# One message pass of every second batch read from the raw adjacency, in a graph network kernel: with a last aggregation in three parts, moved layers, matmuls at the start and adjacency loads of one chunk

## The chip, the cores and the metric

The kernel runs on one core of a Trainium2 chip, as one program. The metric is the device time of one execution in microseconds (us), lower is better. The kernel before takes 730.47 us, the median of three runs (729.5 to 731.51). The profile is of one further execution, of 730.89 us.

## The reference

Eight graphs of 1024 nodes with 64 features each pass through four graph networks. After each network the result is added to its input and normalised over the features. Everything is float32. `A` below is one graph's 1024 x 1024 adjacency matrix.

```python
x = ln(x + tanh(concat([x, A @ x]) @ W1 + b1) @ W2 + b2)
x = ln(x + (A @ (x @ W)) + b)
h = x @ W_embed
for i in range(3):
    h = relu(A @ (h @ Wl[i] + bl[i]))
x = ln(x + (h @ W_proj + b_proj) * mask)
h = x
for i in range(3):
    h = relu(A @ (h @ Wi[i] + bi[i]))
x = ln(x + (h @ Wout + bout) * mask)        # ln: (x - mean) / sqrt(var + 1e-5)
```

The edge branch of the first network does not reach the output and is not computed. There are eight products with `A` per graph, and they are nearly all of the work.

## The kernel before

**Names.** A product with `A` is an aggregation, numbered `k` = 0 to 7. Batches are worked on in four pairs `u`; in a pair `s` = 0 and `s` = 1 alternate: (0,0), (0,1), (1,0), (1,1), ... (7,1). While TensorE runs the aggregation of one batch, ScalarE, VectorE and GpSimd bring the other batch from its finished aggregation to its next operand. A chunk is 128 of the 1024 nodes; the adjacency of a batch is eight chunks of 128 x 1024 in the tile `raw`, of which there is one for both batches. A slot is two chunks.

**Two forms of aggregation.** Aggregation 0 multiplies float32 `x_in` with float32 `raw` (`aggregate_x`, L861): 16 matmuls with a stationary tile of 128 x 64, and each of them stands in the trace as two records. The two halves of the nodes go to different rows of the result. The others (`aggregate`, L891) work with rounded parts: `a_hi` is the adjacency rounded to a shorter float (ScalarE, L423), `a_lo` what is left over (VectorE, L577), each 128 x 2048 elements for a slot. The features are split in the same way into a rounded part (ScalarE, L479) and a remainder (VectorE, L583), in the tile `stat`, or `xstat` for k = 2 and 5. For k = 0, 1, 2, 5 an aggregation has 32 matmuls, otherwise 48, each with 512 columns. (1,1) first runs all its products with `a_hi` and then all with `a_lo`, since `a_lo` of that batch is still being made.

**Layers inside an aggregation.** After an aggregation ScalarE copies the result to `work` (L453), and TensorE multiplies it by the layer's weights. That is placed inside the next batch's aggregation, after so many of its matmuls; `DENSE_AT` holds the two places, and `stage` runs them. A layer to 64 features is `narrow_layer` (L770), and for k = 0 `paired_layer` (L808), which takes both node halves from different rows of `work`.

**Normalisation.** `norm` on VectorE adds the residual (L642), sums squares (L648), takes the reciprocal (L669), scales (L672) and makes the remainder of the next operand (L583); ScalarE squares (L468), takes the root (L473) and rounds (L479). Each engine works through its instructions in the written order. After the norm of (0,1) VectorE makes the last slots of `a_lo` of batch 1, and only then comes the norm of (1,0).

**Loads.** SyncE issues one DMA for a slot of `raw`, 1 MB. For the first batch nothing holds them back. A slot of the next batch waits until TensorE's aggregation 0 has read the slot, and until VectorE has made its `a_lo`.

**The end.** (7,1) is one aggregation in two halves of 512 columns, then its layer, its norm over two halves and one store of 256 KB.

Of the kernel before, what the change touches and what calls it, by code (L numbers as in the profile page):

```python
# [7 lines left out]
P = 128  # L8
B, N, D, HID = 8, 1024, 64, 128
CH = N // P  # L10
# [43 lines left out]
DENSE_AT |= {(0, 0): (4, 6), (0, 1): (5, 12), (7, 1): (6, 6), (1, 0): (5, 16), (1, 1): (5, 16)}  # L54
# [5 lines left out]
DENSE_OF = {0: 0, 1: 4, 4: 8, 7: 12}  # L60
N_DENSE = 16
# [4 lines left out]
NARROW_K = (0, 1, 2, 5)  # L66
SUMMED_K = (2, 5)
ORDER = [(k, s) for k in range(8) for s in range(2)]

FILLS = [(k, s) for k in (2, 5) for s in range(2)]  # L70

def graph_networks(nc: bass.Bass, x, x_feat, adj_t, mask, weights, whole, biases, out):
    with ExitStack() as ctx:
# [67 lines left out]
        raw_loaded = sems("raw_loaded", SLOTS)  # L141
# [31 lines left out]
        power_set = sem("power_set")  # L173
        ln_rstd = sems("ln_rstd", 2)
# [11 lines left out]
        def n_stat(k, h, u):  # L186
            return u * 14 + (2 * (k - 1) + h + 1)
# [17 lines left out]
        def n_dense(k, h, u):  # L205
            return u * N_DENSE + DENSE_OF[k] + 2 * (h + 1)

# [23 lines left out]

        def per_node(a, h=None):
# [12 lines left out]
        def stat_lo(s, k, h):  # L245
# [3 lines left out]
            return stat[s][:, h * HC:(h + 1) * HC, w:2 * w]  # L249

# [15 lines left out]
        def _(sp):  # L266
            def load_raw(s, u, slots=range(SLOTS)):
                b = batch(s, u)
                empty = s == 0 and begins(u)
                for j in slots:  # L270
                    if not empty:
# [3 lines left out]
                        else:  # L275
                            sp.wait_ge(agg_done[1 - s], n_agg(0, 1, u if s == 1 else u - 1))
                        sp.wait_ge(a_lo_ready[j], b)
                    sp.dma_start(raw[:, 2 * j:2 * j + 2, :], adj_t[b, :, 2 * j:2 * j + 2, :]).then_inc(raw_loaded[j], 16)

            def load_x(s, u):  # L280
                if not begins(u):

                    sp.wait_ge(x_centered[s], u)
                    sp.wait_ge(agg_done[s], n_agg(0, 1, u - 1))
                sp.dma_start(x_in[s][:], x[batch(s, u)]).then_inc(x_loaded[s], 16)
# [10 lines left out]
            def load_mask(s, u):  # L296
# [3 lines left out]
                sp.dma_start(mk[s][:], mask[batch(s, u)]).then_inc(mask_loaded[s], 16)  # L300

# [18 lines left out]
            def pair(u, more):  # L320
# [11 lines left out]
                store(1, u)  # L332
                if more:
                    load_mask(1, u + 1)
# [3 lines left out]
            sp.wait_ge(out_stored, 16 * B)  # L338

        @block.gpsimd  # L340
        def _(pool):
# [23 lines left out]
            def residual(s, u, k):  # L365
# [14 lines left out]
                pool.wait_ge(stat_ready[s], n_stat(k + 1, 1, u))  # L380
                term = per_feature("gcn") if k == 0 else spare[:]
                nc.gpsimd.tensor_tensor(xn[s][:], xn[s][:], term, ALU.add).then_inc(xb_ready[s], 1)  # L382
# [28 lines left out]
        def _(act):  # L411
            def split_adj(s, u, freed, slots=range(SLOTS)):

                b = batch(s, u)
                for j in slots:
                    act.wait_ge(raw_loaded[j], (b + 1) * 16)
# [32 lines left out]
            def take_aggregate(k, s, u, halves=range(2)):  # L449

                for h in halves:
                    act.wait_ge(agg_done[s], n_agg(k, h, u))
                    nc.scalar.activation(work[s][:, cols(h)], agg[s][:, cols(h)],  # L453
                                         ACT.Copy if k == 1 else ACT.Relu).then_inc(work_ready[s], 1)

# [25 lines left out]
            def norm(k, s, u):  # L481
# [8 lines left out]
                if k < 7:  # L490
# [33 lines left out]
            def pair(u, more):  # L524
# [37 lines left out]
                else:  # L562
                    for s in range(2):
                        finish(7, s, u)
                        norm(7, s, u)
# [5 lines left out]
        def _(dve):  # L571
# [8 lines left out]
            def split_stat(s, u, k, source, h):  # L580

                dve.wait_ge(stat_hi_ready[s], n_stat(k, h, u))
# [50 lines left out]
            def add_residual(k, s, u):  # L633

                dve.wait_ge(xb_ready[s], n_residual(k, u))
                for h in range(2):
# [3 lines left out]
                    else:  # L640
                        dve.wait_ge(node_done[s], n_dense(k, 1 if k == 0 else h, u))
                        nc.vector.tensor_tensor(y(s, h), network_out(k, s, h), half_of(xn[s], h), ALU.add).then_inc(y_done[s], 1)  # L642
# [32 lines left out]
            def norm(k, s, u):  # L675
# [3 lines left out]
                if k < 7:  # L679
                    for h in range(2):  # L680
                        split_stat(s, u, k + 1, features_of(xn[s], k + 1, h), h)

# [10 lines left out]

            nc.vector.memset(ln_q[0][:], 0.0).then_inc(y_masked, 3)
# [29 lines left out]
            def pair(u, more):  # L724
                if not begins(u):
                    split_adj(1, u, range(1, 2))
                norm(0, 1, u)
                split_adj(1, u, range(1 if begins(u) else 2, SLOTS))
                for k, s in ORDER[2:-2]:
# [12 lines left out]
                else:  # L742
                    for s in range(2):
                        norm(7, s, u)
# [5 lines left out]
        def _(pe):  # L750
# [64 lines left out]
            def first_dense(k, s, u):  # L815
# [7 lines left out]
                for h in range(2):  # L823
# [7 lines left out]
                    else:  # L831
# [152 lines left out]
```

## Time and profile before

| | |
|---|---|
| median of three runs | 730.47 us |
| the profiled execution | 730.89 us |
| its span, first to last instruction | 729.1 us |
| TensorE matmul busy | 708.1 us, 97% |
| VectorE, ScalarE, GpSimd busy | 313.6, 278.6, 107.5 us |
| mean granted TensorE clock | 0.994 |
| aggregation L891, all forms | 2304 matmuls |
| aggregation 0, L861 | 256 records, 60.8 us |
| loads of `raw` | 32 DMAs of 1 MB, median 5.8 us to landing |

The busy time of TensorE holds overlapping records, so it does not say how close the engine is to its peak. The starts of its instructions say more: an aggregation matmul of 512 columns follows the last after 0.227 us where nothing holds it. The span is divided into the opening (up to about 30 us), four pairs of about 176 us each that overlap at their seams, and the end.

### The profile page before, as it was taken

The page shows a single profiled execution, that of the slowest core. Times are in us where ns is not written, and L with a number is a line of the kernel's source. Part 1 is how long each engine was busy: PE and PEld are TensorE (multiplying, and loading weights), DVE is VectorE, ACT ScalarE, POOL GpSimd, SP SyncE. Part 2 cuts the span into 40 slices and gives each one's busy share as a digit, 9 for nine tenths or more (in the row PEclk, how much of TensorE's full clock was granted, in tenths as well). Part 3 has the DMA queues.
Part 4 walks back from the last instruction along what each step waited for, and adds up shares of the span by engine and source line. Part 5 has one row for each costly group of instructions (what it writes and reads, how often), then busy time and mean ns, then how long its engine had stood idle before and what let it go on. Part 6 is the DMA issues. An engine that isn't in the chain of part 4 may idle for free.

```text
span 729.1 us, 9904 instructions
## 1 busy us (share of the span) xinstructions
PE 708.1 (97%) x4196; PEld 548.5 (75%) x4196; DVE 313.6 (43%) x532; ACT 278.6 (38%) x460; POOL 107.5 (15%) x113
## 2 busy tenths in 40 slices
PE   6889999999999999999999999999999999999996
PEld 1358888888557888888766788888855788888885
DVE  5674222522777221441567532232276743134213
ACT  5543322523455421441455432243255543125212
POOL 0351001000325100100035400100023520010000
PEclk9998999999999999999999999999999999999999
DMA  9850000000536000000153400000034000000000
GB/s 347 295 202 16 0 1 1 1 1 0 206 103 242 1 1 1 1 0 1 62 200 131 160 1 1 0 1 1 1 116 145 17 0 1 1 1 1 1 0 30
DMA packets 10108, 41.70 MB, mean 57 GB/s; under 512 B 2384, under 2 KB 2512, under 8 KB 5968
## 3 DMA queue, kind: packets, MB, share of 16 engines
q1 hardware_dynamic: 10064, 41.06, 15.7%
q8 instruction: 33, 0.54, 0.3%
q14 instruction: 11, 0.09, 0.0%
HBM read 38.96 MB, written 2.10 MB: 56 GB/s over the span
## 4 chain that ended last, share of the span: by engine, by line
PE 87%; DVE 6%; DMA 3%; ACT 2%; POOL 1%; issue 1%; SPq 0%; DVEq 0%
PE agg L891 67%; PE agg L861 6%; PE agg L783 4%; PE den L783 4%; DVE a_lo L577 3%; DMA raw<-adj_t 3%; PE den L770 3%; PE den L757 2%; POOL ln_d L362 1%; PE den L796 1%; DVE ln_q L648 1%; PE agg L808 1%; ACT work L468 1%; DVE work L642 0%; DVE xn L672 0%
## 5 line engine op out<-in xcount | busy, mean ns | idle before, releaser
L891 PE MATMUL agg<-a_hi,stat 128*128 128x512 f32 x1152 | 362.1, 394 | 0.8 <-DVE stat L583 0.8
L891 PEld LDWEIGHTS agg<-a_hi,stat 128*128 128x128 f32 x1152 | 212.8, 188 | 53.5 <-issue 8.1
L891 PE MATMUL agg<-a_lo,stat 128*128 128x512 f32 x640 | 240.3, 390 | 1.0 <-DVE a_lo L577 1.0
L891 PEld LDWEIGHTS agg<-a_lo,stat 128*128 128x128 f32 x640 | 120.1, 188 | 29.4 <-issue 3.2
L453 ACT ACTIVATE work<-agg 128x512 f32<-128x512 f32 x80 | 46.8, 596 | 181.6 <-PE agg L891 181.6
L891 PE MATMUL agg<-a_hi,xstat 128*128 128x512 f32 x256 | 102.0, 398 | 3.1 <-DVE xstat L583 3.1
L891 PE MATMUL agg<-a_lo,xstat 128*128 128x512 f32 x256 | 102.0, 398 | 0.0
L577 DVE TENSOR_TENSOR a_lo<-raw,a_hi 128x2048 fp32r<-128x2048 f32 x32 | 79.7, 2510 | 24.8 <-ACT a_hi L423 24.6
L600 DVE TENSOR_TENSOR work<-den,bias 128x512 f32<-128x512 f32 x32 | 22.2, 693 | 142.1 <-PE den L783 142.1
L511 ACT ACTIVATE stat<-work 128x512 fp32r<-128x512 f32 x64 | 40.5, 633 | 87.9 <-DVE work L600 87.9
L861 PE MATMUL agg<-raw,x_in 128*64 128x512 f32 x256 | 60.8, 617 | 9.6 <-DMA raw<-adj_t 9.6
L423 ACT ACTIVATE a_hi<-raw 128x2048 fp32r<-128x2048 f32 x32 | 60.6, 1902 | 9.0 <-DMA raw<-adj_t 6.5
L382 POOL TENSOR_TENSOR xn<-xn,spare 128x512 f32<-128x512 f32 x16 | 20.6, 1290 | 292.8 <-DVE xstat L583 292.8
L891 PEld LDWEIGHTS agg<-a_hi,xstat 128*128 128x128 f32 x256 | 48.8, 191 | 14.8 <-DVE xstat L583 4.8
L891 PEld LDWEIGHTS agg<-a_lo,xstat 128*128 128x128 f32 x256 | 48.8, 190 | 10.0
L468 ACT ACTIVATE work<-work 128x256 f32<-128x256 f32 x64 | 24.3, 418 | 83.4 <-DVE work L639 42.3
L613 DVE TENSOR_TENSOR work<-den,mk 128x256 f32<-128x256 f32 x32 | 12.9, 423 | 89.7 <-PE den L770 89.7
L600 DVE TENSOR_TENSOR work<-agg,bias 128x512 f32<-128x512 f32 x32 | 22.2, 692 | 65.1 <-PE agg L783 65.1
L861 PEld LDWEIGHTS agg<-raw,x_in 128*64 128x64 f32 x256 | 17.7, 141 | 42.9 <-issue 37.6
L583 DVE TENSOR_TENSOR stat<-work,stat 128x512 fp32r<-128x512 f32 x64 | 44.0, 687 | 3.3
L358 POOL TENSOR_TENSOR ln_d<-ln_q,eps 128x4 f32<-128x4 f32 x28 | 5.7, 202 | 225.7 <-DVE ln_q L648 223.9
L590 DVE TENSOR_TENSOR feat_mix<-agg,feat_hi 64x512 fp32r<-64x512 f32 x32 | 21.8, 681 | 35.4 <-ACT feat_hi L444 35.1
(63 smaller groups left out, 552.6 us busy)
## 6 DMA issues: line engine op xcount, KB each, us to landing
raw<-adj_t SPq DMA_DIRECT2D x32, 1024.0 KB, 5.8
x_in<-x SPq DMA_DIRECT2D x8, 256.0 KB, 6.0
node_in<-x_feat SPq DMA_DIRECT2D x16, 128.0 KB, 6.1
out<-spare SPq DMA_DIRECT2D x8, 256.0 KB, 2.0
w_whole<-whole SPq DMA_DIRECT2D x1, 352.0 KB, 10.1
bias<-biases SPq DMA_DIRECT2D x1, 352.0 KB, 10.4
work<-weights SPq DMA_DIRECT2D x1, 320.0 KB, 11.2
mk<-mask SPq DMA_DIRECT2D x8, 4.0 KB, 7.2
```

Source lines behind the costliest of these rows:

```text
L423: nc.scalar.activation(a_hi[s][:, 2 * j:2 * j + 2], raw[:, 2 * j:2 * j + 2], ACT.Copy).then_inc(a_hi_ready[j], 1)
L453: nc.scalar.activation(work[s][:, cols(h)], agg[s][:, cols(h)], ACT.Copy if k == 1 else ACT.Relu).then_inc(work_ready[s], 1)
L468: nc.scalar.activation(sq(s, h), y(s, h), ACT.Square, scale=D ** -0.5).then_inc(ln_squared[s], 1)
L511: nc.scalar.activation(stat_hi(s, k + 1, h), node_form(work[s], h), ACT.Copy).then_inc(stat_hi_ready[s], 1)
L577: nc.vector.tensor_tensor(a_lo[s][:, 2 * j:2 * j + 2], raw[:, 2 * j:2 * j + 2], a_hi[s][:, 2 * j:2 * j + 2].bitcast(F32), ALU.subtract).th ...
L583: nc.vector.tensor_tensor(stat_lo(s, k, h), source, stat_hi(s, k, h).bitcast(F32), ALU.subtract).then_inc(stat_ready[s], 1)
L590: nc.vector.tensor_tensor(feat_mix[rows(0), cols(h)], agg[s][rows(0), cols(h)], feat_hi[rows(0), cols(h)].bitcast(F32), ALU.subtract).then ...
L600: nc.vector.tensor_tensor(node_form(work[s], h), node_form(source, h), b_all, ALU.add).then_inc(msg_biased[s], 1)
L770: ins = nc.tensor.matmul(target[rows(part), out_at:out_at + D], work[s][:, nodes_at:nodes_at + D], w_whole[:, at:at + D], start=True, stop ...
L783: ins = nc.tensor.matmul(target[:, out_at:out_at + width], work[s][:, c * P:(c + 1) * P], w_whole[:, at:at + width], start=True, stop=True)
L861: ins = nc.tensor.matmul(agg[s][rows(h), 0:HALF], x_in[s][:, c, :], raw[:, c, cols(h)], start=(c == 0), stop=(c == CH - 1))
L891: ins = nc.tensor.matmul(agg[s][:, cols(h)], stationary[:, c, at], src[s][:, c, cols(h)], start=(c == 0 and i == 0), stop=(c == CH - 1 and ...
```

## The change

- `ON_RAW`: the aggregation (1,1) is done like aggregation 0, as float32 `xn` times float32 `raw` (`aggregate_xn`, 16 matmuls). So the operand of (1,1) is no longer rounded and split, its result is copied by one ScalarE instruction and its layer is `paired_layer`. The residual with its bias goes to `x_in[1]`, since `xn[1]` is being read. The load of `raw` for the next pair and of `x_in[1]` wait for it.
- VectorE makes the slots 1, 2 and 3 of batch 1's `a_lo` one at a time: after the norm of (0,1), of (1,0) and of (1,1).
- `DENSE_AT`: the layers of (1,0), (1,1), (4,0), (4,1) have other places.
- The last aggregation is done in three parts of 4, 2 and 2 chunks of nodes, each with its copy, layer, norm and store.
- Five matmuls on zeros (`spare`) stand ahead of TensorE's first aggregation.
- Each chunk of `raw` has a DMA (512 KB) and a semaphore of its own; aggregation 0 waits for chunks, ScalarE's rounding still for both chunks of a slot.

```diff
-DENSE_AT |= {(0, 0): (4, 6), (0, 1): (5, 12), (7, 1): (6, 6), (1, 0): (5, 16), (1, 1): (5, 16)}
+DENSE_AT |= {(0, 0): (4, 6), (0, 1): (5, 12), (7, 1): (6, 6), (1, 0): (4, 4), (1, 1): (6, 6), (4, 0): (8, 8), (4, 1): (8, 8)}
...
+ON_RAW = ((0, 0), (0, 1), (1, 1))
+PARTS = [(0, HC), (HC, HC + 2), (HC + 2, CH)]
...
+                        if s == 0:
+                            sp.wait_ge(agg_done[1], n_agg(1, 1, u - 1))
                         sp.wait_ge(a_lo_ready[j], b)
-                    sp.dma_start(raw[:, 2 * j:2 * j + 2, :], adj_t[b, :, 2 * j:2 * j + 2, :]).then_inc(raw_loaded[j], 16)
+                    for c in (2 * j, 2 * j + 1):
+                        sp.dma_start(raw[:, c, :], adj_t[b, :, c, :]).then_inc(raw_loaded[c], 16)
...
+                if (k + 1, s) in ON_RAW:
+                    pool.wait_ge(ln_scaled[s], n_node(k, 1, u))
+                else:
+                    pool.wait_ge(stat_ready[s], n_stat(k + 1, s, 1, u))
...
+                if (k, s) in ON_RAW:
+                    act.wait_ge(agg_done[s], n_agg(k, 1, u))
+                    nc.scalar.activation(work[s][:, 0:HALF], agg[s][:, 0:HALF], ACT.Copy).then_inc(work_ready[s], 2)
+                    return
...
+                    finish(7, 0, u)
+                    norm(7, 0, u)
+                    act.wait_ge(ln_scaled[0], n_node(7, 1, u))
+                    last_refill(u, 0)
+                    last_refill(u, 1)
+                    last_norm(u, 0)
+                    last_norm(u, 1)
+                    last_refill(u, 2)
+                    last_norm(u, 2)
...
+            nc.vector.memset(spare[:], 0.0).then_inc(idle_set, 1)
...
-                if not begins(u):
-                    split_adj(1, u, range(1, 2))
                 norm(0, 1, u)
-                split_adj(1, u, range(1 if begins(u) else 2, SLOTS))
-                for k, s in ORDER[2:-2]:
+                split_adj(1, u, range(1, 2))
+                norm(1, 0, u)
+                split_adj(1, u, range(2, 3))
+                norm(1, 1, u)
+                split_adj(1, u, range(3, SLOTS))
+                for k, s in ORDER[4:-2]:
                     finish(k, s, u)
...
+                if k == 1 and (k, s) in ON_RAW:
+                    pe.wait_ge(work_ready[s], n_work(k, 1, u))
+                    for half in paired_layer(den[s], s, NODE_W[k]):
+                        half.then_inc(node_done[s], 1)
...
+            def aggregate_xn(s, u, start, stop):
+                for n in list(range(CH * 2))[start:stop]:
+                    c, h = divmod(n, 2)
+                    if c % HC == 0 and h == 0:
+                        pe.wait_ge(ln_scaled[s], n_node(0, c // HC, u))
+                    ins = nc.tensor.matmul(agg[s][rows(h), 0:HALF], xn[s][:, c, :], raw[:, c, cols(h)],
+                                           start=(c == 0), stop=(c == CH - 1))
+                    if c == CH - 1:
+                        ins.then_inc(agg_done[s], 1)
...
+            for _ in range(5):
+                nc.tensor.matmul(den[1][:, 0:4 * D], spare[:, 0:2, :], spare[:, 0:4, :], start=True, stop=True)
...
-                    stage(7, 1, u, 7, 0, u)
-                    first_dense(7, 1, u)
+                    last_aggregate(u, 0, 0, 6)
+                    first_dense(7, 0, u)
+                    last_aggregate(u, 0, 6, None)
+                    last_aggregate(u, 1, 0, 10)
+                    last_dense(u, 0)
+                    last_aggregate(u, 1, 10, None)
+                    last_aggregate(u, 2, 0, 8)
+                    last_dense(u, 1)
+                    last_aggregate(u, 2, 8, None)
+                    last_dense(u, 2)
```

TensorE's queue in the first pair, from the end of (1,0) to the first layer inside (2,0), before:

```order
L891 MATMUL agg<-a_lo,stat 128x512
L891 MATMUL agg<-a_hi,stat 128x512 x5
L770 MATMUL den<-w_whole,work 64x64 x16
L891 MATMUL agg<-a_hi,stat 128x512 x11
L891 MATMUL agg<-a_lo,stat 128x512 x16
L891 MATMUL agg<-a_hi,xstat 128x512
```

The same place in the changed kernel (L991 is the aggregation on rounded parts, L963 the one on `raw`, L855 `narrow_layer`):

```order
L991 MATMUL agg<-a_lo,stat 128x512
L963 MATMUL agg<-raw,xn 64x512 x4
L855 MATMUL den<-w_whole,work 64x64 x16
L963 MATMUL agg<-raw,xn 64x512 x12
L991 MATMUL agg<-a_hi,xstat 128x512
```

Of (1,1), 32 matmuls on rounded parts have become 16 on `raw`, and the layer of (1,0) stands after four of them.

VectorE's queue in the first pair from the norm of (0,1) to the norm of (1,1), before (L577 is `a_lo`, L642 the residual, L672 the scaling, L583 the remainder):

```order
L642 TENSOR_TENSOR work<-agg,xn 128x256 x2
L648 TENSOR_REDUCE ln_q<-work 128x4 x2
L672 TENSOR_TENSOR xn<-work,ln_d 128x256 x2
L583 TENSOR_TENSOR stat<-xn,stat 128x4x64 x2
L577 TENSOR_TENSOR a_lo<-raw,a_hi 128x2048 x3
L642 TENSOR_TENSOR work<-den,xn 128x256 x2
L648 TENSOR_REDUCE ln_q<-work 128x4 x2
L669 RECIPROCAL ln_d<-ln_d 128x4 x2
L672 TENSOR_TENSOR xn<-work,ln_d 128x256 x2
L583 TENSOR_TENSOR xstat<-xn,xstat 128x4x63 x2
L642 TENSOR_TENSOR work<-den,xn 128x256 x2
```

The same stretch in the changed kernel (L637 is `a_lo`, L702 the residual, L732 the scaling, L643 the remainder):

```order
L702 TENSOR_TENSOR work<-agg,xn 128x256 x2
L708 TENSOR_REDUCE ln_q<-work 128x4 x2
L732 TENSOR_TENSOR xn<-work,ln_d 128x256 x2
L637 TENSOR_TENSOR a_lo<-raw,a_hi 128x2048
L702 TENSOR_TENSOR work<-den,xn 128x256 x2
L708 TENSOR_REDUCE ln_q<-work 128x4 x2
L729 RECIPROCAL ln_d<-ln_d 128x4 x2
L732 TENSOR_TENSOR xn<-work,ln_d 128x256 x2
L643 TENSOR_TENSOR xstat<-xn,xstat 128x4x63 x2
L637 TENSOR_TENSOR a_lo<-raw,a_hi 128x2048
L702 TENSOR_TENSOR work<-den,x_in 128x256 x2
```

One `a_lo` instead of three stands ahead of the norm of (1,0), and the remainder L583 of (1,1)'s operand is gone; the other two `a_lo` follow the norms of (1,0) and of (1,1).

## Rows read from the trace of the kernel before

**Rows 1.** The page: share of the span in the chain that ended last, by engine.

```profile
PE 87%; DVE 6%; DMA 3%; ACT 2%; POOL 1%; issue 1%; SPq 0%; DVEq 0%
```

**Rows 2.** Waits of TensorE: who waited for whom, us in total, times, longest.

```profile
PE agg L861 <- DMA raw<-adj_t: 9.6, 4, 6.3
PE agg L891 <- DVE xstat L583: 3.1, 4, 2.1
...
PE agg L891 <- DVE stat L583: 0.8, 4, 0.2
```

**Rows 3.** Timeline of the opening: start, us, engine, line, operation, count [idle before].

```profile
7.99 0.26 PEld L861 LDWEIGHTS agg<-raw,x_in 128*64 128x64 f32 x2 [0.59 <-issue]
...
12.07 0.15 PEld L861 LDWEIGHTS agg<-raw,x_in 128*64 128x64 f32 x2 [0.27 <-issue]
...
14.18 1.91 ACT L423 ACTIVATE a_hi<-raw 128x2048 fp32r<-128x2048 f32 x1 [1.07 <-DMA raw<-adj_t]
...
16.16 1.21 ACT L433 ACTIVATE node_in<-agg 64x512 f32<-64x512 f32 x2
...
27.64 0.99 DVE L583 TENSOR_TENSOR stat<-xn,stat 128x256 fp32r<-128x256 f32 x2
...
28.47 1.94 PE L861 MATMUL agg<-raw,x_in 128*64 128x512 f32 x8 [1.95 <-DMA raw<-adj_t]
```

**Rows 4.** Loads: stretch, its length, clock, DMA share, GB/s; DMA issues of the page.

```profile
15.00:30.00 15.00, 1.00 1.01 377
...
out<-spare SPq DMA_DIRECT2D x8, 256.0 KB, 2.0
```

**Rows 5.** Timeline of the first pair, end of (1,0) to (2,0).

```profile
39.65 0.39 PE L891 MATMUL agg<-a_lo,stat 128*128 128x512 f32 x1
...
40.23 1.45 PE L891 MATMUL agg<-a_hi,stat 128*128 128x512 f32 x5 [0.20 <-DVE stat L583]
40.67 8.44 DVE L577 TENSOR_TENSOR a_lo<-raw,a_hi 128x2048 fp32r<-128x2048 f32 x3
...
52.49 0.79 PE L891 MATMUL agg<-a_hi,xstat 128*128 128x512 f32 x1 [2.13 <-DVE xstat L583]
...
60.57 0.60 ACT L444 ACTIVATE feat_hi<-agg 128x512 fp32r<-128x512 f32 x1 [0.63 <-PE agg L891]
```

**Rows 6.** Timeline of the second pair, end of (0,1) to (2,0).

```profile
211.86 0.50 PE L891 MATMUL agg<-a_hi,stat 128*128 128x512 f32 x1
...
221.75 1.43 PE L891 MATMUL agg<-a_hi,stat 128*128 128x512 f32 x5 [0.20 <-DVE stat L583]
222.19 5.38 DVE L577 TENSOR_TENSOR a_lo<-raw,a_hi 128x2048 fp32r<-128x2048 f32 x2
...
227.50 0.74 DVE L642 TENSOR_TENSOR work<-den,xn 128x256 f32<-128x256 f32 x2
...
230.48 0.76 DVE L583 TENSOR_TENSOR xstat<-xn,xstat 128x252 fp32r<-128x252 f32 x2
...
230.95 0.50 PE L891 MATMUL agg<-a_hi,xstat 128*128 128x512 f32 x1 [0.33 <-DVE xstat L583]
...
236.41 0.58 ACT L444 ACTIVATE feat_hi<-agg 128x512 fp32r<-128x512 f32 x1
```

**Rows 7.** Chain in order of time: a layer, the start of (0,1), the last matmuls.

```profile
89.14 1.78 PE den L783 x16
...
203.97 2.73 PE agg L861 x12
...
712.29 9.76 PE agg L891 x42
```

**Rows 8.** TensorE's groups by shape: the narrow and the paired layer.

```profile
L770 PE MATMUL den<-w_whole,work 128*64 128x64 f32 x768 | 28.4, 228 | 0.1
...
L808 PE MATMUL agg<-w_whole,work 64*64 64x64 f32 x256 | 5.6, 224 | 0.0
```

**Rows 9.** Timeline of the end: the last scaling.

```profile
725.93 0.73 DVE L672 TENSOR_TENSOR spare<-work,ln_d 128x256 f32<-128x256 f32 x2
```

More of the change, by code:

```diff
@@ L249, in stat_lo, with biased @@
             return stat[s][:, h * HC:(h + 1) * HC, w:2 * w]
+        def biased(s, k):
+            return x_in[s] if (k, s) == (1, 1) else xn[s]
         def chunks(h):
@@ L300, in load_mask, with store_parts @@
                 sp.dma_start(mk[s][:], mask[batch(s, u)]).then_inc(mask_loaded[s], 16)
+            def store_parts(u):
+                for p, (c0, c1) in enumerate(PARTS):
+                    sp.wait_ge(ln_scaled[1], n_node(7, 0, u) + p)
+                    sp.dma_start(out[batch(1, u), :, c0:c1, :], spare[:, c0:c1, :]).then_inc(out_stored, 16)
             def store(s, u):
@@ L489, in norm @@
                         root(k, s, u, h)
-                if k < 7:
+                if k < 7 and (k + 1, s) not in ON_RAW:
                     for h in range(2):
@@ L742, in pair @@
                 else:
-                    for s in range(2):
-                        norm(7, s, u)
+                    norm(7, 0, u)
+                    dve.wait_ge(ln_scaled[0], n_node(7, 1, u))
+                    for p in range(len(PARTS)):
+                        last_norm(u, p)
             for u in range(PAIRS):
@@ L830, in first_dense @@
                         node_layer(den[s], s, MSG_W[k], HID, h).then_inc(msg_done[s], 1)
-                    else:
+                    elif (k, s) not in ON_RAW:
                         pe.wait_ge(work_ready[s], n_work(k, h, u))
@@ L871, in aggregate @@
                     aggregate_x(s, u, start, stop)
+                    return
+                if (k, s) in ON_RAW:
+                    aggregate_xn(s, u, start, stop)
                     return
@@ L897, in aggregate, with last_aggregate, last_dense @@
                         ins.then_inc(a_freed[s], 1)
+            def last_aggregate(u, p, start, stop):
+                c0, c1 = PARTS[p]
+                terms = [(a_hi, slice(0, P)), (a_hi, slice(P, 2 * P)), (a_lo, slice(0, P))]
+                steps = [(c, i) for c in range(CH) for i in range(len(terms))]
+                for c, i in steps[start:stop]:
+                    if p == 0 and c % HC == 0 and i == 0:
+                        pe.wait_ge(stat_ready[1], n_stat(7, 1, c // HC, u))
+                    src, at = terms[i]
+                    ins = nc.tensor.matmul(last_agg(p), stat[1][:, c, at], src[1][:, c, c0 * P:c1 * P],
+                                           start=(c == 0 and i == 0), stop=(c == CH - 1 and i == len(terms) - 1))
+                    if c == CH - 1 and i == len(terms) - 1:
+                        ins.then_inc(agg_done[1], 1)
+            def last_dense(u, p):
+                at = WHOLE_COL[NODE_W[7]]
+                pe.wait_ge(work_ready[1], n_work(7, 0, u) + p)
+                for i, c in enumerate(range(*PARTS[p])):
+                    for part in range(2):
+                        nodes_at = c * P + part * D
+                        ins = nc.tensor.matmul(last_den(p)[rows(part), i * D:(i + 1) * D], work[1][:, nodes_at:nodes_at + D],
+                                               w_whole[:, at:at + D], start=True, stop=True)
+                        if c == PARTS[p][1] - 1:
+                            ins.then_inc(node_done[1], 1)
             def stage(k, s, u, k0, s0, u0):
```

89 lines of the change are left out of this document (62 added, 27 removed).

## The prediction, made before the changed kernel ran

> **What bounds the kernel now.** I read the chain of waits first. TensorE is 87% of it and nothing else over 6% [rows 1]: what the change takes off TensorE's queue counts in full, and what it takes off another engine counts only where TensorE waits. So the list of TensorE's waits comes next. It is short: 9.6 us on loads of `raw`, all in the opening, 3.1 us on `xstat` and 0.8 us on `stat`, each four times, once a pair [rows 2]. A wait's own length is not all it costs, so third come the timelines, where I compare starts of the same stage in the first pair and in the second.
>
> - First pair: (1,1) starts at 40.23 and (2,0) at 52.49, 12.26 us. The first half of (2,0) is done when ScalarE takes it at 60.57, 8.08 us later [rows 5].
> - Second pair: (1,1) from 221.75 to 230.95, 9.20 us; the first half of (2,0) to 236.41, 5.46 us [rows 6].
>
> The first pair loses 3.06 + 2.62 = 5.68 us. The reader sees why in rows 5: VectorE makes three slots of `a_lo` in one go, 8.44 us from 40.67, with the norm of (1,0) behind them, so `xstat` comes late and TensorE waits 2.13 us. The second 2.62 us is the clock: after this thin stretch the first matmul of (2,0) has a record of 0.79 us against 0.50 in the second pair, the lower of the two levels.
>
> **The change, part by part** (against the profiled execution, span 729.1).
>
> *(1,1) on `raw`.* The trace of before has the same pass: (0,1) of the second pair runs from 203.97 to 211.86, 7.89 us, with a narrow layer inside it [rows 6, 7], which is what (1,1) will be. Against 9.20 us that is 1.31 us a pair. 0.33 of it is the wait on `xstat`, which must not come back.
>
> *The seam (1,0) to (1,1).* The first matmul of (1,1) starts 0.58 us after the last of (1,0) [rows 5] where 0.227 is the rhythm, because it waits for the remainder. That remainder is gone; the pass needs only the scaled `xn`, made before it. 0.35 us a pair.
>
> *Layer of (1,1).* A narrow layer costs 28.4 us / 24 = 1.18, a paired one 5.6 / 8 = 0.70 [rows 8]: 0.48 us a pair.
>
> *Four pairs.* 4 x (1.31 + 0.35 + 0.48) = 8.6 us. *First pair's excess:* with one `a_lo` ahead of the norm instead of three, all 5.7 us, if no new wait appears.
>
> *What is late next.* Count from the start of (1,1) in a middle pair. VectorE makes slot 1 in 5.38 / 2 = 2.7 us [rows 6]. The layer of (1,0) ends near 2.9 (four matmuls 1.7, then 1.18). From the residual to the end of `xstat` before took 227.50 to 231.24, 3.74 us [rows 6], so `xstat` is ready at about 6.7, and TensorE wants it at 7.9: 1.2 us of slack. VectorE then makes slot 2, to 9.4. The layer of (1,1) ends at about 7.9 + 1.4 + 0.7 = 10.0, its norm at 13.8, slot 3 at 16.5, and the two differences for (2,0)'s lift (0.7 us each, as estimated from the scalings of like width) at about 17.9. TensorE wants them from 7.9 + 7.3 + 0.7 + eight matmuls = 17.7. That is even, so I charge 0.1 us a pair, +0.4. Bounds: 0, and 1.0 a pair if VectorE's `a_lo` is slowed beside GpSimd more than here.
>
> *Loads for the next pair* now start after (1,1), some 14 us later than before, for data needed over 100 us later. The later `a_lo` slots of batch 1 are needed by (2,1) only. Both are covered, and without that cover a slot would cost about 3 us.
>
> *Loads in pieces.* In the opening DMA runs at 377 GB/s with a share of 1.01 [rows 4]: bytes bind, and the bytes do not change. What changes is TensorE's work after the last landing. The last slot of (0,1) lands at 28.47 and leaves 1.94 us of matmuls [rows 3]; by chunks 0.97 us are left: -1.0. The operand of (1,0) is ready at 28.63 [rows 3], so it does not take the wait over. In (0,0) the same gain is hidden: ScalarE rounds the last slot from 14.18 to 16.09 and takes the result at 16.16 [rows 3]. Bounds: -1.9 if pieces also land earlier, and on the other side the slow rival below. The DMA page of the Trainium skill ("DMA: Bandwidth & Descriptors", section "Measured") asks for 1 MiB or more a DMA and would price halving at a fixed cost of about 2 us for each of 16 pieces. The trace speaks against adding such costs up here, since the share of 1.01 shows that they overlap.
>
> *Matmuls on zeros.* Before, two records of weights come every 0.85 us at 7.99 and every 0.42 us at 12.07 [rows 3]: TensorE starts at 1.2 GHz and is at 2.4 GHz by 12 us. The zeros move that forward, but the pass is paced by landings and ends with the last one: 0. Their end, near 6 us, is about when the first chunk can start. "TensorE: Matmul & The Clock Gate" of the Trainium skill, section "Part 1: The HAM clock gate", says that activity releases the throttle, so it would have them save about half of those cold microseconds, 2 us; by rows 3 the saving has nowhere to go.
>
> *Layers of (4,0) and (4,1)* two matmuls later: 0, bounds 0 and +0.5 in a pair.
>
> *The end.* Before, the last aggregation ends at 722.05 (712.29 + 9.76) [rows 7] and the last scaling at 726.66 [rows 9], 4.6 us. After, 24 matmuls of 512 columns become 48 of 256. The rhythm of 512 is 9.76 / 42 = 0.232 us; a matmul of 128 columns with its weights comes every 1.78 / 16 = 0.111 us [rows 7]. So one of 256 takes between 0.111 and 0.232; I take 0.12, since the 128-wide weights get through at 0.111. That is 5.8 for 5.6 us, +0.2. The layers of six chunks, 0.9 us, now stand ahead of the end: aggregation done at about 723.1. The chain behind it has quarter-width operations, 3.0 us by halving the shares that go with width, and ScalarE reaches the last copy about 0.5 us late, since it does both earlier norms first. Scaling done near 726.6, and a store a quarter as large: -0.3. Bounds: -1.5, and +5.5 if 256 columns take as long as 512.
>
> **Sum.** -8.6 - 5.7 + 0.4 - 1.0 - 0.3 = -15.2, span 713.9. The profiled execution had 1.8 us beyond its span and lay 0.4 above the median of the runs: 715.7, or 715.3 against the median. I say 715.4.
>
> **Rivals.**
> - *A wait takes the old one's place.* If VectorE is late for (2,0) or for its lift by 1 us in each pair, 4 us come back, and with a lower clock behind it once 2 more: 719 to 722. For it: the even count at 17.7. Against it: 1.2 us of slack at `xstat`. 0.14.
> - *The end gets longer,* at 0.188 us a matmul, the length of a weight load's record: 48 x 0.068 = 3.3 us, 718.7. Against it: 0.111 in rows 7. 0.08.
> - *The clock falls in the opening.* With pieces and a warm engine, TensorE is idle between landings. The low clock cost 2.62 us after 52 us; here it would cost 3 to 6: 718 to 721. 0.06.
> - *Slower.* Pieces land one after another. A store of 256 KB alone takes 2.0 us [rows 4], of which 0.7 are bytes at 377 GB/s, so 1.3 are fixed. Sixteen pieces of 1.3 + 1.4 us are 43 us, the other 1.8 MB of the opening 5 more: the opening ends at 49 instead of 28.5, +20.5, less the 14.2 of the rest: 737. It decides above 14 us of lost opening: the 10.3 MB that 377 GB/s bring in 27.3 us would take over 41.5, a rate under some 248 GB/s. Against it: rows 4. The page above points this way. 0.03.
> - *More than I count,* by an earlier first landing and a shorter end: 711 to 713. 0.07.
> - *The forecast itself:* 713 to 718. 0.62.
>
> **Range and chances.** 712.5 to 720.5 leaves out the slow case and the far ends of the others. A measurement of this kernel can tell 0.3%, 2.2 us. Faster 0.96 (all but the slow rival and a rest), same 0.01, slower 0.03.
>
> **What would show it.** (1,1) to (2,0) at 7.9 us in every pair, the first included; no wait on `xstat` there, and none or under 0.3 us on the lift of (2,0); the first half of (2,0) at 5.5 us in the first pair; full clock throughout; the last landing in the opening at 28.5 or before with 1 us of matmuls behind it; 0.12 us a matmul in the two last parts. It is wrong if the opening ends after 30.5, if waits on VectorE are over 1 us a pair, or if 256 columns cost over 0.15 us.

## The result and the profile after

The changed kernel takes 718.31 us (median of four runs, 718.03 to 721.71), the kernel before 730.15 on the same chips. The ratio is 0.9846, with a 95% interval of 0.9813 to 0.9879. That is 12 us faster. The forecast was 715.4 with a range of 712.5 to 720.5, so the time lies in the range, 2.9 us above the forecast, and just outside 713 to 718, to which the prediction gave its largest chance. The table below shows where nearly all of the 2.9 us are: in the opening. The profiled execution took 718.27 us, with a span of 716.5.

Here are the page's lines of the changed kernel for the span, the busy time of each engine, the chain that ended last and the loads (KB each, us to landing).

```profile
span 716.5 us, 10014 instructions
...
PE 705.1 (98%) x4230; PEld 534.0 (75%) x4230; DVE 304.9 (43%) x532; ACT 274.5 (38%) x451; POOL 115.5 (16%) x113
...
PE 95%; DMA 3%; DVE 1%; SPq 1%; ACT 1%; issue 0%; DVEq 0%; ACTq 0%
...
raw<-adj_t SPq DMA_DIRECT2D x64, 512.0 KB, 6.2
```

TensorE is 95% of the chain where it was 87% [rows 1], and VectorE's share is down from 6% to 1%. These are the waits of TensorE in the changed kernel (who waited for whom, us in total, times, longest):

```profile
PE agg L950 <- DMA raw<-adj_t: 3.7, 8, 1.1
PE den L881 <- ACT node_in L468: 1.5, 1, 1.5
PE den L1036 <- DVE spare L774: 1.5, 1, 1.5
PE den L1020 <- ACT work L500: 0.5, 1, 0.5
```

The three waits on VectorE's `xstat`, `stat` and `a_lo` of before (the first two in [rows 2]) are gone, all of them. What is left is the opening and short waits around it and at the end. The sum of the waits for loads fell from 9.6 [rows 2] to 3.7 us, and yet the opening is longer, as the table below shows. Two things make the sum smaller without an earlier landing: the zeros keep TensorE busy until 6.1 us, during most of the longest old wait (6.3), and with chunks it stands still eight times for at most 1.1 us. A sum of waits says how long an engine stood still, not when the last landing came.

The chain of the changed kernel in order of time (start, us, what) gives the starts of the same stages as [rows 7]: the pass (0,1) in the second, third and fourth pair.

```profile
197.64 2.73 PE agg L950 x12
...
371.32 2.73 PE agg L950 x12
...
544.99 2.73 PE agg L950 x12
```

In the kernel before, (0,1) of the second pair started at 203.97 [rows 7], and its chain has for the fourth:

```profile
555.30 2.73 PE agg L861 x12
```

Laid against each other:

| stretch | before | after | difference | as predicted |
|---|---|---|---|---|
| start to first matmul of (1,0), first pair | 30.33 | 31.86 | +1.5 | -1.0 |
| from there to (0,1) of the second pair | 173.64 | 165.78 | -7.9 | -7.7 |
| from there to (0,1) of the fourth pair, two pairs | 351.33 | 347.35 | -4.0 | -4.1 |
| from there to the end of the span | 173.80 | 171.51 | -2.3 | -2.3 |
| sum | 729.1 | 716.5 | -12.6 | -15.2 |

All but the first line agree within 0.2 us.

Timeline of the changed kernel, first pair (start, us, engine, line, what), the stretch that answers to [rows 5]:

```profile
41.17 0.39 PE L991 MATMUL agg<-a_lo,stat 128*128 128x512 f32 x1
41.28 2.29 DVE L637 TENSOR_TENSOR a_lo<-raw,a_hi 128x2048 fp32r<-128x2048 f32 x1
...
41.49 1.08 PE L963 MATMUL agg<-raw,xn 128*64 128x512 f32 x4
...
47.09 0.76 DVE L643 TENSOR_TENSOR xstat<-xn,xstat 128x252 fp32r<-128x252 f32 x2
...
47.77 2.28 DVE L637 TENSOR_TENSOR a_lo<-raw,a_hi 128x2048 fp32r<-128x2048 f32 x1
...
49.44 0.50 PE L991 MATMUL agg<-a_hi,xstat 128*128 128x512 f32 x1
```

(1,1) to (2,0) is 7.95 us where it was 12.26, and in the second pair it is 7.95 too where it was 9.20:

```profile
215.15 1.94 PE L963 MATMUL agg<-raw,xn 128*64 128x512 f32 x8
...
223.10 0.50 PE L991 MATMUL agg<-a_hi,xstat 128*128 128x512 f32 x1
```

In the first pair `xstat` is ready at 47.85, 1.6 us before TensorE wants it. The first matmul of (2,0) has a record of 0.50 us and not of 0.79: the clock is at its higher level.

Timeline of the opening of the changed kernel, where one step of the prediction failed; it answers to [rows 3]:

```profile
16.90 1.91 ACT L458 ACTIVATE a_hi<-raw 128x2048 fp32r<-128x2048 f32 x1 [1.57 <-DMA raw<-adj_t]
...
30.85 1.08 PE L950 MATMUL agg<-raw,x_in 128*64 128x512 f32 x4 [0.50 <-DMA raw<-adj_t]
...
31.86 0.50 PE L991 MATMUL agg<-a_hi,stat 128*128 128x512 f32 x1
```

The last slot of the first batch is rounded at 16.90 instead of 14.18, and the last chunk of the second batch lands at 30.85 instead of 28.47 [rows 3]. Only 1.0 us of matmuls stand behind it, as planned, and that takes back 0.9 of the 2.4.

### The profile page after: what moved, and what is told of

It is laid out like the page before. It is cut to its first block, busy times and chain, and to the rows that moved or that the text cites. A ratio compares the mean times of both kernels' runs of the same rounds, so it can differ in the third digit from the quotient of the medians.

```text
span 716.5 us, 10014 instructions
## 1 busy us (share of the span) xinstructions
PE 705.1 (98%) x4230; PEld 534.0 (75%) x4230; DVE 304.9 (43%) x532; ACT 274.5 (38%) x451; POOL 115.5 (16%) x113
## 4 chain that ended last, share of the span: by engine, by line
PE 95%; DMA 3%; DVE 1%; SPq 1%; ACT 1%; issue 0%; DVEq 0%; ACTq 0%
PE agg L991 69%; PE agg L950 6%; PE agg L868 4%; PE den L868 4%; PE agg L963 4%; DMA raw<-adj_t 3%; PE den L855 3%; PE den L842 2%; PE agg L1008 1%; PE den L881 1%; PE agg L893 1%; SPq L301 1%; PE den L893 0%; DVE a_lo L637 0%; ACT a_hi L458 0%
## 5 line engine op out<-in xcount | busy, mean ns | idle before, releaser
L991 PE MATMUL agg<-a_hi,stat 128*128 128x512 f32 x1056 | 334.7, 393 | 0.0
L991 PEld LDWEIGHTS agg<-a_hi,stat 128*128 128x128 f32 x1056 | 195.8, 188 | 47.2 <-issue 8.1
L991 PE MATMUL agg<-a_lo,stat 128*128 128x512 f32 x560 | 219.0, 391 | 0.0
L991 PEld LDWEIGHTS agg<-a_lo,stat 128*128 128x128 f32 x560 | 105.1, 188 | 25.1 <-issue 3.2
L493 ACT ACTIVATE work<-agg 128x512 f32<-128x512 f32 x70 | 41.8, 597 | 177.6 <-PE agg L991 177.6
L991 PE MATMUL agg<-a_hi,xstat 128*128 128x512 f32 x256 | 101.1, 395 | 0.0
L991 PE MATMUL agg<-a_lo,xstat 128*128 128x512 f32 x256 | 100.4, 392 | 0.0
L637 DVE TENSOR_TENSOR a_lo<-raw,a_hi 128x2048 fp32r<-128x2048 f32 x32 | 72.9, 2289 | 27.5 <-ACT a_hi L458 27.3
L416 POOL TENSOR_TENSOR xn<-xn,spare 128x512 f32<-128x512 f32 x16 | 36.0, 2251 | 276.4 <-DVE xstat L643 276.4
L991 PEld LDWEIGHTS agg<-a_hi,xstat 128*128 128x128 f32 x256 | 48.1, 188 | 13.3 <-issue 3.2
L991 PEld LDWEIGHTS agg<-a_lo,xstat 128*128 128x128 f32 x256 | 48.1, 188 | 9.5
L643 DVE TENSOR_TENSOR stat<-work,stat 128x512 fp32r<-128x512 f32 x64 | 44.0, 687 | 3.3
L868 PEld LDWEIGHTS agg<-w_whole,work 128*128 128x128 f32 x256 | 31.0, 191 | 1.2
```

The source lines that it names most:

```text
L416: nc.gpsimd.tensor_tensor(biased(s, k + 1)[:], xn[s][:], term, ALU.add).then_inc(xb_ready[s], 1)
L637: nc.vector.tensor_tensor(a_lo[s][:, 2 * j:2 * j + 2], raw[:, 2 * j:2 * j + 2], a_hi[s][:, 2 * j:2 * j + 2].bitcast(F32), ALU.subtract).th ...
L643: nc.vector.tensor_tensor(stat_lo(s, k, h), source, stat_hi(s, k, h).bitcast(F32), ALU.subtract).then_inc(stat_ready[s], 1)
L868: ins = nc.tensor.matmul(target[:, out_at:out_at + width], work[s][:, c * P:(c + 1) * P], w_whole[:, at:at + width], start=True, stop=True)
L991: ins = nc.tensor.matmul(agg[s][:, cols(h)], stationary[:, c, at], src[s][:, c, cols(h)], start=(c == 0 and i == 0), stop=(c == CH - 1 and ...
```

## The experiments

"Second experiment's kernel" below is the changed kernel with pieces in one slot only.

### 1. Slots of 1 MB again

`in_pieces` says which slots are loaded as two chunks, here none; the experiments 2, 9 and 10 change only this function.

```diff
+def in_pieces(b, j):
+    return False
...
-                    for c in (2 * j, 2 * j + 1):
-                        sp.dma_start(raw[:, c, :], adj_t[b, :, c, :]).then_inc(raw_loaded[c], 16)
+                    if in_pieces(b, j):
+                        for c in (2 * j, 2 * j + 1):
+                            sp.dma_start(raw[:, c, :], adj_t[b, :, c, :]).then_inc(raw_loaded[c], 16)
+                    else:
+                        sp.dma_start(raw[:, 2 * j:2 * j + 2, :], adj_t[b, :, 2 * j:2 * j + 2, :]).then_inc(raw_loaded[2 * j], 16)
```

> The changed kernel with every load of raw again one DMA for a slot of two chunks. Theory A (pieces slow the opening: the first loads move at 291 to 354 GB/s instead of 355 to 438, so the last landing comes at 30.85 instead of 28.47): with slots the first slot is there near 6.1, the last near 28.5 and the first matmul of (1,0) starts near 30.4 instead of 31.9; 716.8 us. Theory B (the late landings have nothing to do with the pieces, but with the zero matmuls, the memset or chance): the last slot still lands near 30.9, with 1.94 us of matmuls behind it instead of 1.0, (1,0) starts near 32.8; 719.2 us.

717.23 us (716.61 to 718.7), span 714.8 in the profile. The last slot of the first batch is rounded at 14.56 and (1,0) starts at 30.23. Theory A holds: with slots the opening is as it was before.

The rates of the loads, for a stretch its length, clock, DMA share and GB/s. The changed kernel:

```profile
4.00:8.00 4.00, 1.00 0.99 345
20.00:24.00 4.00, 0.60 1.03 410
```

The same with slots:

```profile
4.00:8.00 4.00, 1.00 1.01 424
20.00:24.00 4.00, 1.00 1.01 422
```

The share of busy DMA engines is about 1 in all four. So a full share says that the engines have something to do, not that they move bytes as fast as they can. These two stretches are not the only slow ones: from 16 to 20 us the changed kernel moves 375 GB/s, with slots it is 431.

### 2. Pieces for one slot only

```diff
+def in_pieces(b, j):
+    return b == 1 and j == SLOTS - 1
```

> The changed kernel with pieces only in one place: the last slot of batch 1's first load, the one that TensorE waits for last in the opening; all other loads are whole slots. Theory A: landing of the last chunk near 28.5 with 1.0 us of matmuls behind it, (1,0) starts near 29.4 (if its operand, which before was ready at 28.6, is in time); 715.8 us. Theory B: as the changed kernel, 718.3 us.

716.38 us (716.07 to 716.84), ratio to before 0.9795 (0.9776 to 0.9813), span 714.3. The timeline of the opening:

```profile
28.70 1.08 PE L964 MATMUL agg<-raw,x_in 128*64 128x512 f32 x4 [1.33 <-DMA raw<-adj_t]
29.04 0.29 DVE L807 CAST w_hi<-work 128x256 fp32r<-128x256 f32 x1
...
29.71 0.50 PE L1005 MATMUL agg<-a_hi,stat 128*128 128x512 f32 x1
```

The last landing is at 28.70, with 1.0 us behind it, and (1,0) starts at 29.71: 0.5 us before the kernel with slots, 2.15 us before the changed kernel. The predicted gain of a piece is real, but only the last slot has it to give. The version beats both kernels, the changed one by 1.9 us by the medians of two series of runs.

### 3. Without the zeros

```diff
-            for _ in range(5):
-                nc.tensor.matmul(den[1][:, 0:4 * D], spare[:, 0:2, :], spare[:, 0:4, :], start=True, stop=True)
```

> The changed kernel without the five matmuls on zeros. Theory A: they play no part in the landings; the last landing stays near 30.9, the total within 0.5 us of 718.3, and the clock does not fall near 20 us because the matmuls of (0,0) take longer at the low clock and leave TensorE fewer gaps. Theory C (the zeros, by an early and then falling clock, cost the opening): (1,0) starts at least 1 us earlier than 31.9, 717.3 us or less.

718.63 us (717.76 to 719.35), the changed kernel's 718.31 within its spread. The last landing is at 30.33 and (1,0) starts at 31.34, 0.5 us earlier than in the changed kernel. That is about the spread of landings with pieces (30.85, 30.33, 30.01 in three kernels), and less than theory C asks for. The zeros give nothing, and the landings are late without them too.

### 4. The kernel before with pieces alone

```diff
-                    sp.dma_start(raw[:, 2 * j:2 * j + 2, :], adj_t[b, :, 2 * j:2 * j + 2, :]).then_inc(raw_loaded[j], 16)
+                    for c in (2 * j, 2 * j + 1):
+                        sp.dma_start(raw[:, c, :], adj_t[b, :, c, :]).then_inc(raw_loaded[c], 16)
```

> The kernel before with only the loads of raw by chunks and the waits of TensorE for chunks. Theory A: last landing near 30.9 instead of 28.5, 1 us of matmuls instead of 1.9, (1,0) starts 1.5 us later than 30.3; 732.0 us. Theory B: last landing at 28.5 and 1 us saved; 729.5 us.

731.58 us (twelve runs, 729.29 to 734.24) against 731.29 for before (seventeen runs), ratio 1.0008 (0.9993 to 1.0023). The last landing is at 30.01, (1,0) starts at 31.02 and not at 30.33: 0.7 us later where theory A said 1.5. The direction is theory A's, with half of the size.

The profiled execution of this kernel holds a surprise. Its span is 727.5 us, less than the 729.1 of before, although its opening is longer. Its first pair has the same wait for `xstat`, 2.12 us, and yet ScalarE takes the first half of (2,0) 5.46 us after its start and not 8.08 [rows 5]:

```profile
53.17 0.50 PE L893 MATMUL agg<-a_hi,xstat 128*128 128x512 f32 x1 [2.12 <-DVE xstat L585]
...
58.63 0.58 ACT L446 ACTIVATE feat_hi<-agg 128x512 fp32r<-128x512 f32 x1
```

What differs is the clock in the stretch behind that wait (stretch, length, clock, DMA share, GB/s). This kernel:

```profile
50.00:60.00 10.00, 1.00 0.67 236
```

The kernel before:

```profile
50.00:60.00 10.00, 0.66 0.56 191
```

The granted clock fell in one execution and not in the other. The difference, 8.08 - 5.46 = 2.62 us, is just what the prediction gave to the clock, so the price was read rightly. But it belongs to the one profiled execution, and others need not pay it there. The 31 other runs of the kernel before that stand beside these experiments have no timeline, but their time goes with their mean granted clock: 728.8 to 729.9 us at 0.995 to 0.998, 730.8 to 731.9 at 0.993 to 0.994, 732.2 to 733.0 at 0.991 to 0.992. The profiled execution of before was near the middle (730.89 at 0.994), and so the sum made from it fits the medians.

### 5. Short rows in few DMAs

```diff
+                    if b == 0:
+                        c = 4 * (j // 2) + j % 2
+                        sp.dma_start(raw[:, c:c + 3:2, :], adj_t[b, :, c:c + 3:2, :]).then_inc(raw_loaded[c], 16)
```

> Slots of 1 MB everywhere, but the four DMAs of the very first batch each take two chunks that don't lie side by side (0 and 2, 1 and 3, 4 and 6, 5 and 7), so a row of a partition is two runs of 4 KB instead of one of 8 KB; as few DMAs as with slots. Theory R (the short rows are what slows the opening): 4 to 8 us move at 345 to 367 GB/s and ScalarE starts to round the last slot at 15.8 or later, as with pieces (16.90, 16.10, 15.82). Theory N (the number of DMAs is): 414 GB/s or more, and 14.2 to 14.6, as with slots (14.18, 14.56, 14.21).

One run, 716.0 us. The rate of the loads in the first batch, in the columns of experiment 1:

```profile
4.00:8.00 4.00, 1.00 1.03 420
```

And its timeline, ScalarE rounding the last slots of that batch:

```profile
14.58 1.91 ACT L471 ACTIVATE a_hi<-raw 128x2048 fp32r<-128x2048 f32 x1 [2.05 <-DMA raw<-adj_t]
```

420 GB/s, and the last slots are there at 14.58. Theory R falls, by this one execution: runs of 4 KB are as fast as runs of 8 KB when the DMA is 1 MB.

### 6. Long rows in many DMAs

```diff
+                        for i in range(2):
+                            part = slice(i * 64, (i + 1) * 64)
+                            sp.dma_start(raw[part, 2 * j:2 * j + 2, :], adj_t[b, part, 2 * j:2 * j + 2, :]).then_inc(raw_loaded[2 * j + i], 16)
```

> Slots everywhere, but in the very first batch each slot is loaded by two DMAs of 64 partitions each: rows of 8 KB, eight DMAs of 512 KB. Theory R: as with slots, 414 GB/s or more from 4 to 8 us and the last slot's rounding at 14.2 to 14.6. Theory N: as with pieces, 345 to 367 GB/s and 15.8 or later.

One run, 725.7 us, 9 us slower than with slots. The last slot of the first batch is rounded at 22.92, far outside what either theory said. The rate of its loads:

```profile
4.00:8.00 4.00, 1.00 1.01 221
20.00:24.00 4.00, 0.91 1.00 212
```

221 GB/s is half of the rate with slots: the two halves of a slot together moved no faster. So this run has a cost of its own and tells nothing about the number of DMAs; I had meant it as the second half of the test.

### 7. The pass on raw with three slots ahead of the norm

The second experiment's kernel with

```diff
-                split_adj(1, u, range(1, 2))
-                norm(1, 0, u)
-                split_adj(1, u, range(2, 3))
-                norm(1, 1, u)
-                split_adj(1, u, range(3, SLOTS))
+                split_adj(1, u, range(1, SLOTS))
+                norm(1, 0, u)
+                norm(1, 1, u)
```

> The second experiment's kernel (slots but for the last one of the opening, 716.4 us) with VectorE making the slots 1 to 3 of batch 1's a_lo in one go again, ahead of the norm of (1,0); (1,1) still on raw. If the order is what frees (1,0)'s norm: three slots end 6.9 to 8.1 us after the start of (1,1), xstat 3.4 later, at 10.3 to 11.5, and TensorE wants it at 7.95: a wait of 2.3 to 3.5 us in every pair, 9 to 14 us in all, some more where the clock falls; 726 to 732 us. If the pass on raw alone gives the gain, no wait and 716.4.

737.39 us (735.36 to 739.09), ratio to before 1.0081 (1.0054 to 1.0108): slower than before. The first row of TensorE's list of waits:

```profile
PE agg L1003 <- DVE xstat L655: 14.3, 4, 3.6
```

The timeline of its first pair, VectorE's three slots and TensorE's start of (2,0):

```profile
38.74 8.43 DVE L649 TENSOR_TENSOR a_lo<-raw,a_hi 128x2048 fp32r<-128x2048 f32 x3
...
50.55 0.79 PE L1003 MATMUL agg<-a_hi,xstat 128*128 128x512 f32 x1 [3.56 <-DVE xstat L655]
```

The waits are 3.6 us a pair, just over the expected 2.3 to 3.5, but the total is over the expected 726 to 732. It is 21 us over the second experiment's, and the waits are 14.3 of that. The record of 0.79 us behind the wait is the lower clock. All four pairs have such a record, and the mean granted clock of the run is 0.986: I had priced that too low.

This order is the one of before only in the first pair. There the other pairs made slot 1 ahead of the norm of (0,1), and two slots, 5.38 us, stood ahead of the norm of (1,0) [rows 6]. Here it is three, in the second pair too:

```profile
217.50 8.43 DVE L649 TENSOR_TENSOR a_lo<-raw,a_hi 128x2048 fp32r<-128x2048 f32 x3
...
229.30 0.79 PE L1003 MATMUL agg<-a_hi,xstat 128*128 128x512 f32 x1 [3.58 <-DVE xstat L655]
```

The third slot is 8.43 - 5.38 = 3.05 us, so an estimate for the true old order is a wait of about 0.5 us in each of the three later pairs and a total some 9 us below this run's: about 728 us, which is not above the kernel before. The run shows that slots ahead of the norm make TensorE wait. It does not show that the pass on raw with the order of before is slower.

### 8. VectorE's new order with the old (1,1)

The kernel before with

```diff
-                split_adj(1, u, range(1 if begins(u) else 2, SLOTS))
-                for k, s in ORDER[2:-2]:
+                if begins(u):
+                    split_adj(1, u, range(1, 2))
+                norm(1, 0, u)
+                split_adj(1, u, range(2, SLOTS))
+                for k, s in ORDER[3:-2]:
```

> The kernel before with only VectorE's order changed: the norm of (1,0) stands ahead of slots 2 and 3 of batch 1's a_lo; (1,1) still on rounded parts, so TensorE needs these slots inside (1,1). If the pass on raw is what makes the order possible: in the middle pairs slot 2 comes 2.7 us and slot 3 some 3.8 us after TensorE could use it, (2,0) starts 3.5 us later than before; in the first pair about 1 us later; in all 8 to 13 us slower, 739 to 744. If the order alone gives the gain, 3 to 6 us faster than 730.

746.76 us (744.71 to 748.58), ratio 1.0209 (1.0177 to 1.0241), above the expected 739 to 744.

The first row of TensorE's list of waits:

```profile
PE agg L894 <- DVE a_lo L577: 13.6, 8, 2.1
```

Eight waits inside (1,1), two a pair, for the slots 2 and 3. The new order alone costs 15 us, for TensorE then waits for `a_lo`. The pass on raw with three slots ahead of the norm costs 21 us against the second experiment, for TensorE then waits for `xstat`. What the pass is worth alone, with the order of before in every pair, no run shows. Together they make the kernel faster: the pass on raw takes the demand for `a_lo` out of (1,1), and the order uses that to bring the norm of (1,0) forward.

### 9 and 10. Pieces in one batch of the opening

```diff
+def in_pieces(b, j):
+    return b == 0
```

> The changed kernel with pieces in the load of the first batch alone (8 DMAs of 512 KB), slots everywhere else. Theory N1 (pieces cost while SyncE issues the opening's burst of DMAs, which they make longer): the last slot of the first batch is rounded at 15.8 to 16.9 instead of 14.2 to 14.6, the last landing of batch 1 stays late too, at 29.8 or later, with 1.94 us of matmuls behind it; 718 us or more. Theory N2 (each piece costs the same everywhere): about half the delay, 15.3 and 29.5.

717.51 us (717.24 to 719.34). The last slot of the first batch is rounded at 15.76, the last landing is at 29.54.

```diff
+def in_pieces(b, j):
+    return b == 1
```

> The same with pieces in the load of the second batch alone. Theory N1: landings as with slots in the first batch (14.2 to 14.6), the last one at 28.4 to 28.9 with 1.0 us behind it, as in the second experiment; 716.4 us. Theory N2: the second batch's landings are late by about 1 us, last one at 29.5; 717.2 us.

The profiled execution took 716.4 us, with the first batch at 14.29 and the last landing at 29.05. Three other runs took 718.1 at a lower mean clock (0.997 against 1.000), so the median of 718.09 says nothing about the landings. Starts of (1,0) from all kernels with their form of loads:

| pieces in | last slot of first batch | last landing | first matmul of (1,0) |
|---|---|---|---|
| none (before; experiment 1) | 14.18; 14.56 | 28.47; 28.36 | 30.33; 30.23 |
| last slot of batch 1 | 14.21 | 28.70 | 29.71 |
| batch 1 | 14.29 | 29.05 | 30.05 |
| batch 0 | 15.76 | 29.54 | 31.40 |
| all (changed; 3; 4) | 16.90; 16.10; 15.82 | 30.85; 30.33; 30.01 | 31.86; 31.34; 31.02 |

Pieces in the first batch delay the last landing by about 1.1 us, pieces in the second by about 0.6. Both theories were too simple: the first burst costs more (N1), and the second batch pays too (N2). With experiment 5 it is the number of DMAs and not the length of rows that goes with the delay. What in a DMA costs this is open. SyncE takes 4.84 us to issue the eight of the first batch, against 1.84 us for four of before and 2.14 for the four of experiment 5, so 0.6 us for a piece against 0.46 to 0.54 for a slot. From 2 to 4 us that may be part of it: the share of the DMA engines is 0.91 with 291 GB/s, before it was 1.01 with 355. From 4 to 8 us it is not, for a delay of the issue would leave the engines idle, and their share is 0.99.

### 11. The old end

The second experiment's kernel with the lines below, and with the copies, norms and the one store of before that go with them:

```diff
-                    last_aggregate(u, 0, 0, 6)
...
-                    last_dense(u, 2)
+                    stage(7, 1, u, 7, 0, u)
+                    first_dense(7, 1, u)
```

> The second experiment's kernel (716.4 us, span 714.3) with the last aggregation, layer, norm and store in the form of before (two halves of 512 columns, one store). My working gave the three parts 0.3 us: span 714.6. If the quartered end is what saves more, 715.5 or above; if it costs, below 714.2.

716.42 us (716.14 to 716.95) against 716.38, span 714.7 against 714.3. By the spans the three parts are worth 0.4 us, by the medians nothing; both are less than the timing can tell. Counted from the start of (7,0)'s last stretch of matmuls (685.89 here, 685.80 in the second experiment) to the end of the span it is 28.8 us against 28.5, so 0.3 of the 0.4 us lie at the end. The rhythm of the narrower matmuls in the changed kernel, from its timeline of the end:

```profile
710.73 0.28 PE L1008 MATMUL agg<-a_lo,stat 128*128 128x256 f32 x1
...
710.85 0.40 PE L1008 MATMUL agg<-a_hi,stat 128*128 128x256 f32 x2
...
711.09 0.28 PE L1008 MATMUL agg<-a_lo,stat 128*128 128x256 f32 x1
...
714.21 0.29 DVE L760 TENSOR_TENSOR spare<-work,ln_d 128x128 f32<-128x128 f32 x1
```

Three matmuls in 0.36 us are 0.12 each, the value I took. From the last matmul (711.37) to the end of the last scaling (714.50) it is 3.1 us where it was 4.6 [rows 7, 9]; the longer matmul part takes nearly all of it back.

### 12. The layers of (4,0) and (4,1) at their old place

```diff
-DENSE_AT |= {(0, 0): (4, 6), (0, 1): (5, 12), (7, 1): (6, 6), (1, 0): (4, 4), (1, 1): (6, 6), (4, 0): (8, 8), (4, 1): (8, 8)}
+DENSE_AT |= {(0, 0): (4, 6), (0, 1): (5, 12), (7, 1): (6, 6), (1, 0): (4, 4), (1, 1): (6, 6)}
```

> The second experiment's kernel with the layers of (4,0) and (4,1) back at 6 instead of 8 matmuls into the next aggregation. My working: nothing waits there either way, span 714.3 within 0.2. If the layers' new place had removed stalls, 0.3 us or more a pair, 715.5; if it costs, 713 or less.

716.19 us (715.98 to 717.16), span 714.2. No difference: nothing waited there before, and nothing does now.

## Why the prediction was right, and the step that was wrong

- **(1,1) on raw.** Predicted 7.89 us from (1,1) to (2,0), measured 7.95 or 7.96 in each of the four pairs. Reading the price of the new form off a stage of the old kernel that already had it was good to 0.1 us. Experiment 7 shows what the step rests on: with three slots ahead of the norm this same pass brings waits of 14.3 us.
- **The seam.** Predicted 0.35 us, measured 0.58 - 0.32 = 0.26. The rest of the 0.58 is not the wait.
- **The paired layer.** A middle pair is 1.99 us shorter (175.66 before, 173.68 after). The pass is 1.25 of it and the seam 0.26, which leaves the predicted 0.48 for the layer.
- **The first pair's excess.** Predicted 5.7, and the stretch as a whole came out at 7.9 against 7.7. But its size was nearly half luck: 2.62 of it are a fall of the clock that experiment 4 did not have in the same place behind the same wait. The change removes the wait; whether an execution of before paid the clock's share here differs.
- **What is late next.** Predicted: no wait on `xstat`, an even count at the lift of (2,0) (the layer behind it, which needs two differences from VectorE), 0.4 us charged. Measured: 1.6 us of slack at `xstat`, and no wait at the lift. VectorE made a slot in 2.29 us and not in 2.7. The 0.4 were not needed.
- **Loads in pieces: the step that failed.** Predicted -1.0, measured +1.5, which is 2.5 of the 2.6 us by which the span missed. I wrote that bytes bind and that the bytes do not change, from a share of 1.01. The matmuls behind the last landing did shrink from 1.94 to 1.0 us. But the last landing came 2.4 us later, because the same bytes in twice as many DMAs move at 345 instead of 414 to 424 GB/s from 4 to 8 us, at 375 instead of 430 from 16 to 20 and at 410 instead of 422 from 20 to 24. The rate stood in the trace only for slots, and I took it over to pieces. The prediction's own sign of being wrong came true here: the opening ends at 31.86, after 30.5. "DMA: Bandwidth & Descriptors" of the Trainium skill asks for 1 MiB or more a DMA in its section "Measured", and its section "Anatomy of one DMA — SWDGE (gpsimd) path" has a fixed cost of about 2 us for each, both for DMAs that GpSimd issues. The direction is what the runs show, the size is not: the delay of 1.5 to 2.4 us over 8 more DMAs of SyncE is 0.2 to 0.3 us each.
- **The zeros.** Predicted 0, and experiment 3 found none. "Full clock throughout" was wrong: the granted clock is at 0.60 on the mean from 20 to 24 us in the changed kernel (experiment 1), after TensorE had stood between landings. That cost nothing that the landings did not cover.
- **The end.** Predicted -0.3; experiment 11 has 0.3 in its profiled execution and nothing in the medians. **The moved layers of k = 4.** Predicted 0, experiment 12: 0.
- **The rivals.** The wait that takes the old one's place did not come here, but experiments 7 and 8 have it, at 14 us each. The slow rival had the right direction, pieces that cost the opening, at about an eighth of its price (2.4 us of later landing, not 20.5). Its mechanism, a fixed 1.3 us for each piece one after another, is not what the runs show. The clock did fall in the opening, to 0.60 from 20 to 24 us, but experiment 3 landed late as well with the clock at 1.00 there: the fall is not what delayed the landings.

## What to carry to other kernels

When an operand comes in two forms, look at what else the expensive form keeps waiting: here the pass on raw data leaves VectorE free to do the norm first, and only with that order are there no waits. The new order without the pass made the kernel 15 us slower. Split a transfer only where something waits for its last part and nothing is queued behind it; elsewhere in a burst leave it whole. And before a wait's surroundings are priced from one profile, check the granted clock there in a second execution.

## What the runs showed of the hardware

- A DMA engine share of 0.99 to 1.01 went with 345 and with 424 GB/s. The share does not tell whether the transfers could be faster.
- DMAs of 1 MB in the first burst of a program: 420 GB/s with runs of 4 KB (one execution), 414 to 426 with runs of 8 KB (four kernels). Twice as many DMAs for the same bytes: 345 to 374 (four kernels).
- Two DMAs of 64 partitions each, one issued behind the other, moved at 221 GB/s together, one of 128 partitions at 424. The profile does not show why.
- VectorE's `a_lo` took 2.28 us when one stood alone beside a GpSimd addition, which then took 3.2 us instead of 1.28; three in a row beside two GpSimd operations took 8.43, 2.8 each.
- The same kernel took 728.8 to 733.0 us in step with its mean granted clock (0.998 to 0.991). Behind the same wait of 2.1 us the clock fell in one profiled execution and not in another, which made 2.62 us; that the whole spread comes from such places is not shown.
